# Block sums of a segment-sum kernel placed inside its sorting loop, with a finer list of blocks and a larger first part of the unsorted tiles

**Profile.** How to read it: one execution, slowest core, us unless ns; L and a number is a source line. 1 busy time by engine, 2 the same in 40 slices (tenths; PEclk the granted TensorE clock), 3 DMA queues, 4 the chain that set the end, 5 groups by cost and what they waited for, 6 DMA issues and landing times.

```text
span 1814.5 us, 48267 instructions
## 1 busy us (share of the span) xinstructions
PE 1525.4 (84%) x16817; PEld 1381.1 (76%) x16817; DVE 1465.4 (81%) x3702; ACT 436.6 (24%) x1278; POOL 1030.1 (57%) x1013
## 2 busy tenths in 40 slices
PE   7456887799898989899898869999999991399997
PEld 3255776688797978788887869999999890299996
DVE  7599779998687969797878748898988880288887
ACT  7412233344353434343342210000000000000005
POOL 1222666565576777777676777777777777400000
PEclk9567989899999999999999989999999995699998
DMA  9622586455577776767776759999999993388882
GB/s 328 240 97 85 162 266 192 146 165 177 164 221 215 225 226 211 228 206 238 210 231 202 234 188 319 332 322 334 321 320 327 325 317 112 116 238 234 230 230 76
DMA packets 348003, 408.82 MB, mean 225 GB/s; under 512 B 30099, under 2 KB 237074, under 8 KB 347634
## 3 DMA queue, kind: packets, MB, share of 16 engines
q1 hardware_dynamic: 252310, 246.12, 45.7%
q0 software_dynamic: 48144, 133.61, 20.1%
q10 hardware_dynamic: 47308, 26.01, 5.2%
HBM read 252.47 MB, written 153.16 MB: 224 GB/s over the span
## 4 chain that ended last, share of the span: by engine, by line
PE 32%; POOL 27%; DVE 18%; issue 13%; ACT 6%; DMA 4%; DVEq 0%; SPq 0%; POOLq 0%; ACTq 0%
POOL bounce L502 24%; PE p_sort L1212 9%; PE p_sort L1167 7%; PE p_sort L1169 6%; PE p_sort L1171 6%; DVE place L937 4%; DMA bounce<-rows,row_at 3%; DVE raw_scan L897 3%; POOL bounce L512 3%; ACT pool_w L559 2%; ACT arena L575 2%; DVE rest L924 2%; DVE low L930 2%; DVE raw_place L892 2%; PE p_rank L1123 1%
## 5 line engine op out<-in xcount | busy, mean ns | idle before, releaser
L1167 PE MATMUL p_sort<-data,place 128*128 128x129 bf16 x3876 | 723.8, 229 | 97.7 <-DVE low L930 89.4
L502 POOL DMA_INDIRECT bounce<-raw,raw_at x642 | 665.5, 1037 | 196.3 <-issue 195.7
L1169 PE MATMUL p_sort<-rest,place 128*128 128x128 bf16 x3888 | 723.2, 227 | 0.0
L1171 PE MATMUL p_sort<-low,place 128*128 128x128 bf16 x3888 | 722.1, 225 | 0.0
L1212 PE MATMUL p_sort<-onehot,pool_w 128*128 128x149 f32 x4208 | 610.6, 299 | 98.0 <-DVE onehot L989 96.8
L1212 PEld LDWEIGHTS p_sort<-onehot,pool_w 128*128 128x128 f32 x4208 | 561.9, 191 | 146.7 <-DMA pool_w<-bounce 71.6
L989 DVE TENSOR_TENSOR onehot<-node_iota,pool_w 128x596 f32<-128x596 f32 x526 | 409.5, 779 | 126.7 <-DMA pool_w<-bounce 92.4
L512 POOL DMA_INDIRECT bounce<-rows,row_at x324 | 342.6, 1058 | 265.0 <-ACT rows L602 197.6
L1167 PEld LDWEIGHTS p_sort<-data,place 128*128 128x128 bf16 x3876 | 385.9, 100 | 119.2 <-issue 101.6
L1169 PEld LDWEIGHTS p_sort<-rest,place 128*128 128x128 bf16 x3888 | 393.2, 101 | 3.1 <-issue 1.6
L1171 PEld LDWEIGHTS p_sort<-low,place 128*128 128x128 bf16 x3888 | 388.8, 100 | 0.0
(11 more groups left out here) (190 smaller groups left out, 738.4 us busy)
## 6 DMA issues: line engine op xcount, KB each, us to landing
pool_w<-bounce SPq DMA_DIRECT2D x526, 258.0 KB
data<-in_edge_attr_dram SPq DMA_DIRECT2D x161, 384.0 KB
raw<-in_edge_attr_dram ACTq DMA_DIRECT2D x58, 384.0 KB
raw<-in_edge_attr_dram SPq DMA_DIRECT2D x49, 384.0 KB
bounce<-zeros SPq DMA_DIRECT2D x5, 2064.0 KB, 19.1
bounce<-raw,raw_at POOLq DMA_INDIRECT x642
bounce<-zeros SPq DMA_DIRECT2D x22, 258.0 KB, 4.2
bounce<-zeros POOLq DMA_DIRECT2D x21, 258.0 KB, 4.6
```

The source lines that it names most:

```text
L502: pool.indirect_dma_start(out=bounce_e[:, :], out_offset=bass.IndirectOffsetOnAxis(ap=raw_at[:, n:n + 1], axis=0), in_=raw[:, n // T % RGR ...
L1167: nc.tensor.matmul(to, lhsT=lhsT, rhs=tile[:, t, :].bitcast(bf16)[:, 1::2], start=(t == 0), stop=False)
L1169: nc.tensor.matmul(to[:, 0:D], lhsT=lhsT, rhs=rest1[:, g % SORTS, t, :].bitcast(bf16)[:, 1::2], start=False, stop=False)
L1171: last = nc.tensor.matmul(to[:, 0:D], lhsT=lhsT, rhs=low[:, g % SORTS, t, :], start=False, stop=(t == T - 1))
```

**Timings so far.**

| what | before |
|---|---|
| measured time, median of 3 | 1814.62 us |
| the profiled execution: its own time | 1816.16 us |
| the profiled execution: span in the trace | 1814.5 us |
| mean granted TensorE clock (1 is 2.4 GHz) | 0.923 |
| TensorE matmul busy | 1525.4 us (84%) |
| VectorE busy | 1465.4 us (81%) |
| GpSimd busy | 1030.1 us (57%) |
| ScalarE busy | 436.6 us (24%) |
| DMA moved | 408.82 MB, mean 225 GB/s |
| sorting loop, by the times of its matmuls | about 150 to 1075 us |
| blocks before the wait for part B | about 1085 to 1500 us |
| blocks after it | about 1570 to 1780 us |

**Task.**

```python
node_feats: x (6250, 128) f32;  edge_attr (206250, 128) f32;  src (206250,) i32, unordered
agg = jax.ops.segment_sum(edge_attr, src, num_segments=6250)
node_in = jnp.concatenate([x, agg], axis=1)
out = (node_in @ W1 + b1) @ W2 + b2
result = _layernorm(x + out)          # eps 1e-5
```

**Change tried.** From group 86 of the sorting loop on, every group is followed by the sum of one block, so 238 of the 526 blocks (`EARLY`) are summed inside the loop and 288 after it. For this the list of blocks has eleven segments in place of two: one for each batch of 36 sorted groups, one for part A and one for part B; a segment's blocks are read only when its rows and all rows before have landed. Part A has 492 tiles instead of 276, with its ranks made in two pieces (156 and 336 tiles). Raw tiles are written at 1.2 per group from group 16 to 86 and at 1.7 per group from then on, 0.9 before; about 488 of the 642 are written by the end of the loop. The ring of block buffers has 7 slots instead of 10 and memory of its own. The nodes' own term is computed from group 6 on instead of 60. In the loop the blocks' PSUM banks are `p_raw` and `p_y`, in turn.

```diff
-    PARTS = ((0, 276), (276, TILES))
+    PARTS = ((0, 492), (492, TILES))
+    PIECES = ((0, 0, 156), (0, 156, 492), (1, 492, TILES))
...
-    PLACES = [Y * S + PARTS[k][1] * P for k in range(2)]
-    BLOCKS = PLACES[1] // S + NB
-    FIRST = -(-(PLACES[0] - NB * (S - 1)) // S)
+    PLACES = [min((s + 1) * BATCH, Y) * S for s in range(BATCHES)] + [Y * S + PARTS[k][1] * P for k in range(2)]
+    SEGS = len(PLACES)
+    BLOCKS = PLACES[-1] // S + NB
+    AFTER = [max(0, -(-(n - NB * (S - 1)) // S)) for n in PLACES[:-1]] + [BLOCKS]
...
+    BLOCK_FROM = 86
+    AHEAD = 4
+    EARLY = Y - BLOCK_FROM
...
-    BLKS = 10
+    BLKS = 7
...
-    RAW_B = 44
+    PIECE_FROM = (0, 20, 140)
...
-    X_AT = 60
+    X_AT = 6
...
     def tiles_after(g):
-        return 0 if g < RAW_FROM else -(-(g - RAW_FROM + 1) * PARTS[0][1] // (Y - RAW_FROM))
+        slow, fast = max(0, min(g, BLOCK_FROM) - RAW_FROM + 1), max(0, g - BLOCK_FROM)
+        return min((12 * slow + 17 * fast) // 10, TILES)
...
# SyncE
+            def load_block(n):
+                if n == 0:
+                    sp.wait_ge(blocks_ready, 2 * len(LISTS))
+                for j in range(SEGS):
+                    if n == (AFTER[j - 1] if j else 0):
+                        for i in range(RSLOTS):
+                            sp.wait_ge(landed[i], DMA * len(range(i, min((j + 1) * BATCH, Y), RSLOTS)))
+                        for i in range(RLOADS):
+                            if j >= BATCHES:
+                                sp.wait_ge(raw_landed[i], DMA * LT * len(range(i, (LOADS_A, LOADS_R)[j - BATCHES], RLOADS)))
+                if n >= BLKS:
+                    sp.wait_ge(block_done, n - BLKS + 1)
+                row = sp.value_load(block_row[0:1, n:n + 1], min_val=0, max_val=(BLOCKS - 1) * P)
+                sp.dma_start(blk[:, n % BLKS, :], bounce[bass.ds(row, P), :]).then_inc(block_loaded[n % BLKS], DMA)
...
             for g in range(Y):
...
+                if g >= BLOCK_FROM - AHEAD:
+                    load_block(g - BLOCK_FROM + AHEAD)
+            for n in range(EARLY + AHEAD, BLOCKS):
+                load_block(n)
...
# GpSimd
-            for n in range(PARTS[1][0], TILES):
+            for n in range(tiles_after(Y - 1), TILES):
                 write_raw(n)
...
# VectorE, in its loop over the groups
-                if 0 <= g - RAW_B < NB + 2:
-                    rank_raw(1, g - RAW_B)
+                for piece in (1, 2):
+                    j, odd = divmod(g - PIECE_FROM[piece], 2)
+                    if 0 <= j < NB + 2 and not odd:
+                        rank_raw(piece, j)
+                if g == BLOCK_FROM:
+                    dve.wait_ge(acc_cleared, 1)
+                if g >= BLOCK_FROM:
+                    sum_block(g - BLOCK_FROM)
+
+            for n in range(EARLY, BLOCKS):
+                sum_block(n)
...
# TensorE
+            def sum_block(n):
+                pe.wait_ge(block_loaded[n % BLKS], DMA * (n // BLKS + 1))
+                free = n - 2 if n < EARLY else n - BANKS if n >= EARLY + BANKS else -1
+                if free >= 0:
+                    pe.wait_ge(block_added, free + 1)
+                pe.wait_ge(onehot_ready, n + 1)
+                for k in range(C):
+                    last = nc.tensor.matmul(p_block(n), lhsT=blk[:, n % BLKS, k * DW:k * DW + D],
+                                            rhs=onehot[:, n % 2, k, :], start=(k == 0), stop=(k == C - 1))
+                last.then_inc(block_done, 1)
...
+                if g >= BLOCK_FROM:
+                    sum_block(g - BLOCK_FROM)
 
             pe.wait_ge(rows_ready, Y)
-            for n in range(BLOCKS):
...
+            for n in range(EARLY, BLOCKS):
+                sum_block(n)
```

More of the change, by code:

```diff
@@ L44, in bass_segment_sum_resnorm_kernel @@
     TILES = RAW * T
-    PARTS = ((0, 276), (276, TILES))
+    PARTS = ((0, 492), (492, TILES))
+    PIECES = ((0, 0, 156), (0, 156, 492), (1, 492, TILES))
+    PW = max(c1 - c0 for _, c0, c1 in PIECES)
     MAIN = (Y - 1) * T
@@ L48, in bass_segment_sum_resnorm_kernel @@
     GP = BATCHES * BATCH
-    PLACES = [Y * S + PARTS[k][1] * P for k in range(2)]
-    BLOCKS = PLACES[1] // S + NB
-    FIRST = -(-(PLACES[0] - NB * (S - 1)) // S)
-    UNUSED = -(-PLACES[1] // S)
-    LISTS = [(n, min(n + 512, BLOCKS)) for n in range(0, BLOCKS, 512)]
+    PLACES = [min((s + 1) * BATCH, Y) * S for s in range(BATCHES)] + [Y * S + PARTS[k][1] * P for k in range(2)]
+    SEGS = len(PLACES)
+    BLOCKS = PLACES[-1] // S + NB
+    AFTER = [max(0, -(-(n - NB * (S - 1)) // S)) for n in PLACES[:-1]] + [BLOCKS]
+    ENDS = [n // S for n in PLACES[:-1]] + [BLOCKS]
+    UNUSED = -(-PLACES[-1] // S)
+    LISTS = [(n, min(n + 512, BLOCKS)) for n in range(0, BLOCKS, 512)]
+    WINDOWS = [(0, BLOCKS)] + [(AFTER[j - 1], ENDS[j]) for j in range(1, SEGS)]
+    WINDOW_AT = [sum(b - a for a, b in WINDOWS[:j]) for j in range(SEGS + 1)]
+    BLOCK_FROM = 86
+    AHEAD = 4
+    EARLY = Y - BLOCK_FROM
     LG = 2
@@ L99, in tiles_after @@
     def tiles_after(g):
-        return 0 if g < RAW_FROM else -(-(g - RAW_FROM + 1) * PARTS[0][1] // (Y - RAW_FROM))
+        slow, fast = max(0, min(g, BLOCK_FROM) - RAW_FROM + 1), max(0, g - BLOCK_FROM)
+        return min((12 * slow + 17 * fast) // 10, TILES)
     def after_group(n):
-        return next(g for g in range(Y) if tiles_after(g) > n)
+        return next((g for g in range(Y) if tiles_after(g) > n), Y)
     def free_at(j):
@@ L180, in bass_segment_sum_resnorm_kernel @@
         raw_base = sb("raw_base", [P, 2, NB], f32)
[L182 to L189, removed]
+        raw_end = sb("raw_end", [P, NB], f32)
+        TABLES = (NT + 1) * D
+        at_f, cnt, u_f = (arena[0:NB, TABLES + i * Y:TABLES + (i + 1) * Y] for i in range(3))
+        at_r, at_t = (arena[0:NB + 1, TABLES + i * Y:TABLES + (i + 1) * Y] for i in range(3, 5))
+        diag = arena[0:NB, TABLES + 5 * Y:TABLES + 5 * Y + 2 * NB].rearrange("p (k b) -> p k b", k=2)
+        LIST_W = WINDOW_AT[-1] + WINDOW_AT[-1] % 2
+        reached, beyond = (arena[0:NB, TABLES + 6 * Y + i * LIST_W // 2:TABLES + 6 * Y + (i + 1) * LIST_W // 2].bitcast(f16)
+                           for i in range(2))
+        assert 2 * NB <= Y and 6 * Y + LIST_W <= ACC and Y <= 512 and BLOCKS <= 512 + 32
         n16 = sb("n16", [NB, Y], f16)
@@ L196, in bass_segment_sum_resnorm_kernel @@
         filled = col[:, 2:4, 0]
[L197 to L200, removed]
+        whole = col[:, 4:5, 0]
+        begin = col[:, 5:6, 0]
         raw_c = col[:, 15:17, 0]
-        end_c, shift_c, spare_c = col[:, 17, :], col[:, 18:20, 0], col[:, 22, :]
+        end_c, spare_c = col[:, 17, :], col[:, 22, :]
         total_c = col[:, 20:22, 0]
-        whole16 = sb("whole16", [NB, 3], f16)
+        upto, wide, first_k, last_k, shift_c, totals = (sb(n, [NB, SEGS], f32) for n in (
+            "upto", "wide", "first_k", "last_k", "shift_c", "totals"))
+        wide16 = sb("wide16", [NB, SEGS + 1], f16)
         end16 = sb("end16", [NB, 1], f16)
         name16 = sb("name16", [NB, 1], f16)
-        shift16 = sb("shift16", [NB, 2], f16)
+        shift16 = sb("shift16", [NB, SEGS], f16)
         last_i, last_neg = sb("last_i", [NB, 1], i32), sb("last_neg", [NB, 1], f32)
@@ L254, in bass_segment_sum_resnorm_kernel, with p_block @@
         p_y = pb("p_y")
-        p_block = [p_sort[i // 2][:, i % 2 * 512:i % 2 * 512 + W] for i in range(BANKS)]
+        def p_block(n):
+            if n < EARLY:
+                return (p_raw, p_y)[n % 2][:, 0:W]
+            i = (n - EARLY) % BANKS
+            return p_sort[i // 2][:, i % 2 * 512:i % 2 * 512 + W]
         p_map = [p_rank, p_raw]
@@ L424, in _ @@
                 sp.dma_start(bounce[bass.ds(row, P), :], zeros[:, :]).then_inc(zeroed, DMA)
+            sp.wait_ge(y0_cleared, 1)
+            sp.dma_start(y0[:, 0:NT, :], x_v).then_inc(x_loaded, DMA)
+            sp.dma_start(y0[0:NREST, NT, :], x[P * NT:NODES, :]).then_inc(x_loaded, DMA)
+            def load_block(n):
[12 more added lines that the diff above has]
+                sp.dma_start(blk[:, n % BLKS, :], bounce[bass.ds(row, P), :]).then_inc(block_loaded[n % BLKS], DMA)
             for g in range(Y):
@@ L485, in _ @@
                            allow_small_or_imprecise_dtypes=True).then_inc(consts_ready, 1)
+            pool.wait_ge(hot_counted, NB)
+            pool.wait_ge(raw_counted, NB)
+            nc.gpsimd.memset(y0[:, NT, :], 0.0).then_inc(y0_cleared, 1)
             pool.wait_ge(zeroed, DMA * len(zero_pieces))
@@ L498, in write_raw @@
                     pool.wait_ge(raw_key_ready, j + 1)
-                for k in range(2):
-                    if n == PARTS[k][0]:
-                        pool.wait_ge(raw_placed, k + 1)
+                for i, (_, c0, _) in enumerate(PIECES):
+                    if n == c0:
+                        pool.wait_ge(raw_placed, i + 1)
                 pool.indirect_dma_start(
@@ L762, in _ @@
+            nc.vector.tensor_copy(wide[:, 0:1], upto[:, 0:1])
```

(139 more changed lines are left out.)

94 lines of the change are left out of this document (43 added, 51 removed).

**Effect.** The edit saved 6.0% of the run time.

The changed kernel takes 1706.88 us, the median of 4 runs (1701.33 to 1708.76), against 1815.4 us for the kernel before on the same chip (1813.03 to 1818.92). The ratio is 0.9396, 95% interval 0.9368 to 0.9423: faster by 6.0%. The profiled execution has a span of 1707.1 us, the one before 1814.5 us, so the two traces differ by 107.4 us.

The account below looks back on a forecast made before the run. TensorE's stream was taken to bound both stages, with idle time to pack. Group 86 at about 400 us, loop end about 1300, writes to 1510, last 120 blocks to 1653, plus 35 us: 1690 us, range 1650 to 1750.

Parts of the forecast that it names:

- The woven loop ends near 1300 us at 3.75 us per group: Sorting loop from group 86 on: 238 groups, each with a block sum, at 3.75 us, ending at about 1300 us.
- TensorE's stream the bound, 3.58 us: Woven group: TensorE needs 2.41 + 1.17 = 3.58 us, against 3.28 for VectorE and 3.56 for GpSimd.
- 0.17 us: Woven group: expected at 3.75 us, above TensorE's 3.58 us, because three engines are this close.
- GpSimd then has 154 tiles left, 202 us, and 8 us of lag and landing: After the loop, from about 1300 us: GpSimd writes 154 tiles in 202 us, plus lag and landing, to 1510 us.
- 120 blocks at 1.18 us, then 35 us: After the raw writes: last 120 blocks at 1.18 us end at 1653 us, then the end stage, 35 us as before.
- The idle time of TensorE ahead of the last blocks: Block stage before 1510 us: TensorE idle for about 20 us.
- Group 86 starts at about 400 us: Sorting loop: group 86 starts at about 400 us, 425 before, since the ranks are spread.
- The sum, 1690 us: Whole kernel: last blocks ending at 1653 us plus the end stage of 35 us give 1690 us.
- The rival: lockstep at 4.4 us per group because the DMA engines are nearly full, 1835 us: Woven groups wait in turn for block loads, landed rows and GpSimd; 4.4 us per group, about 1835 us; chance of slower 0.05.
- 3.05 us of DMA per group: Woven group: DMA for group, block and about 0.2 us for more raw tiles, 3.05 us, 85% of the pace.

**Why the prediction was right.**

I forecast 1690 us (1650 to 1750) and 1706.88 us was measured. The main cause of the 6.0% is the time at which GpSimd's last indirect write lands, and how much block work is left behind it. It lands 43.3 us earlier (1569.05 to 1525.75 us) and 54 fewer blocks, 63.6 us of TensorE, wait for it, together 106.9 of the 107.4 us between the two traces. With part A back at 276 tiles and all else as changed the landing stayed at 1524 us and the kernel took 1770.17 us, 63.3 us more: the second term by itself. With raw tiles written at 1.2 per group all through, TensorE resumed on its last 120 blocks 116 us later and the kernel took 1824.04 us, 117 us more: the first term.

The parts of the change need one another (a group with a block sum behind it is called woven here). With the higher rate of raw tiles but no block in the loop, the kernel took 1912.93 us: the 2.7 writes per group slow the loop from 2.67 to 3.53 us per group, and TensorE is idle a quarter of the time. The woven blocks fill that idle time. Blocks woven at a low rate of raw tiles leave the writes for later: 1824.04 us, no faster than before. The finer list of blocks is what allows a block to be read in mid-loop at all; that part was not tried by itself, nor were the smaller ring of block buffers and the earlier node term.

Step by step:

- *The woven loop ends near 1300 us at 3.75 us per group*: it ended at about 1303 us, at 3.75 us per group. Right in size, and partly by luck, since my reason was wrong in part. I called TensorE's stream the bound, 3.58 us, took GpSimd for 3.56 us (2.7 writes of 1.32 us, gap included; the rows I had named give 1.34 us) and added 0.17 us, worked out from nothing, for three engines so close. GpSimd's writes are the term that I mis-sized: 1.10 us + 0.30 us of gap, not 1.32, so 2.7 x 1.40 = 3.78 us, and they and not TensorE's stream set the pace. The 0.17 us happened to cover that. GpSimd is occupied almost without a break through the stretch. With a third of the sorting matmuls left out, 73 us less of TensorE in 600 us, the pace went only from 3.75 to 3.71 us. TensorE and VectorE are close behind, though: with fewer raw writes the pace stopped at 3.66 us with TensorE busy 95%.
- *GpSimd then has 154 tiles left, 202 us, and 8 us of lag and landing*: after the last sorting matmul at 1303 us GpSimd starts 166 more writes, 162 raw tiles and 4 groups' rows, and the last ends at 1524.4 us. GpSimd is behind by four groups, which is the number of row buffers. With the landing that is 223 us from the end of the loop against the 210 I allowed. This backlog is the other mis-sized term.
- *120 blocks at 1.18 us, then 35 us*: 1530.3 to 1671.7 us, then 35.4 us. Right. The 4.6 us from the last landing to the restart of TensorE (1525.75 to 1530.31) had no term of its own. The idle time of TensorE ahead of the last blocks, forecast at about 20 us, was 14 (26.25 us of matmul in the 40 us from 1500 to 1540).
- *Group 86 starts at about 400 us*: it started at 407 us (422 before). From 260 to 400 us a group took 3.16 us (3.59 before), but from 200 to 260 us 3.69 us (3.16 before). What the spread ranks and what the higher rate of raw tiles did to this was not separated.
- *The sum, 1690 us*: without rounding, its terms 400 + 892.5 + 210 + 141.6 + 35 give 1679 us. The 28 us to the trace's 1707.1 are about 7 for the start of group 86, 3 for the woven groups, 13 for the backlog and 5 for the restart. The rounding up hid 11 of them.
- *The rival: lockstep at 4.4 us per group because the DMA engines are nearly full, 1835 us*: not seen. I had worked out 3.05 us of DMA per group, 85% of 3.58 us but 81% of the 3.75 us forecast, and the DMA share was 0.81. With seven eighths of the block transfers of the loop left out, DMA share 0.63, the time was 1707.06 us, unchanged. Between 450 and 1250 us neither TensorE nor VectorE has a wait put down to a block's load, so seven block buffers were enough there.

**What to carry to other kernels.**

Where one engine's stream must be finished before the last part of the work may begin, add up that stream by itself, gaps included, and then ask how much work is left behind its end; moving work ahead of that point pays one for one, here 1.18 us for each block. Raising the rate of such a stream inside a loop pays only together with other work to fill the idle time it makes: either half of this pair alone cost time or gave none. Take the duration of a GpSimd write from a stretch in which VectorE runs the mix of instructions that it will run, since a write waits for some of them and not for others, and count the backlog that the buffers allow.

**What the runs showed of the hardware.**

- A GpSimd indirect write of 128 rows takes longer beside certain work of VectorE. Its mean was 0.97 us (before, 1480 to 1560 us, while TensorE and VectorE wait most of the time), 1.01 to 1.04 us beside the sorting work alone, 1.10 us beside sorting and one-hot work, and 1.02 us again with the one-hot work cut to 8 of 149 columns, everything else kept. Less DMA traffic (share 0.63 instead of 0.81) left it at 1.08 to 1.10 us, less TensorE work at 1.10. The 0.30 us gap behind a write stayed the same in all of them. The row at the short end, of the kernel before:

```profile
L502 POOL DMA_INDIRECT bounce<-raw,raw_at x63 | 61.4, 974 | 19.2 <-issue 19.2
```

- Single writes show what the mean hides: a write takes 0.96 us, or it starts while a certain VectorE instruction runs and is held until shortly before that instruction's end. Of the kernel before (start us, length us), first two writes and then VectorE beside them:

```profile
1208.88 0.96 POOL L502 DMA_INDIRECT bounce<-raw,raw_at  x1 [0.30 <-issue]
1210.15 1.41 POOL L502 DMA_INDIRECT bounce<-raw,raw_at  x1 [0.30 <-issue]
...
1209.68 0.31 DVE L998 TENSOR_TENSOR arena<-arena,p_sort 128x149 f32 x1
1209.94 0.78 DVE L989 TENSOR_TENSOR onehot<-node_iota,pool_w 128x596 f32<-128x596 f32 x1
```

  The second write starts when the one-hot instruction has 0.57 us left, and takes 0.45 us longer than 0.96. Of the 282 writes between 1100 and 1480 us, 54 start more than 0.04 us into a one-hot instruction and with at least 0.13 us of it left. All 54 take 0.96 us plus what is left, less 0.125 us, to within 0.01 us (mean 1.39 us). None of the other 228 is longer than 0.97 us, among them 123 that start while the add into `acc` runs, whose second input is in PSUM. In the woven stretch of the kernel after, 600 to 1200 us, the same sum holds for all 63 such starts inside the one-hot instruction, and for 78 of 81 and all 77 inside the two subtractions that split the data (L970, L976).
- So the mean depends on where the writes start, and not only on how much one-hot work there is. In the block stage after the loop (1340 to 1500 us) one-hot work takes 103.66 of 160 us (65%), in the woven stretch 122.94 of 600 us (20%), and yet a write takes 1.03 us there (123.65/120) and 1.10 us here: in the block stage few writes start early in a one-hot instruction, and there are no subtractions to wait for.
- The Trainium skill, on the page "SBUF — State Buffer", section "Who interferes with whom", says that a VectorE instruction with two inputs in SBUF contends with a GpSimd instruction that reads SBUF. The one-hot comparison (node numbers and keys of the block) and the two subtractions have two SBUF inputs, the add into `acc` has one. The traces agree with that rule, if an indirect write counts as such an instruction: the first three hold a write up, the last one does not.
- VectorE's load therefore has a second price: with 0.58 us less of it per woven group the group took 0.18 us less, though VectorE itself had been busy only 89% of the time. With writes of 1.10 us GpSimd alone would have needed 3.78 us.
